# Sorting edge records on TensorE: fp32 one-hots with two fp32 values, blocks of 32, and one pair of scatters for two chunks

### What is the reference?

```python
support = layernorm(x) @ W.T + b                 # (6250, 256)
messages = support[dst] * edge_weight[:, None]   # 100,000 edges
x = x + segment_sum(messages, src)               # by src
# then: LSTM (hidden 256) over the layernormed rows, an argmax gate,
# prefix and suffix sums, and the residual
```

### Which lines change?

Records are permuted as fp32: `quad` holds, per record, packed index, weight, slot and column. A record's two values are no longer split. Blocks have 32 records, so 64 places. Two consecutive chunks (a pair, `m`) accumulate in one PSUM bank, and one copy and two scatters serve both. In the loop the copy is ScalarE's, and the permutation of a chunk comes after its eight tiles instead of in their middle. Positions are computed for pairs, so there are half as many row computations (`rows_of_blocks`). Beyond the sorting, the gate inputs of the recurrence are loaded into buffers of their own, and earlier.

```diff
-BLK = 16
+BLK = 32
+SUPERS = CHUNKS // 2
-        val = at(flat_c, 4096, EP, EC // 2, 6, 2, dt=bf16)
-        slot_b = at(flat_c, 6496, EP, EC, dt=bf16)
-        col_b = at(flat_c, 6896, EP, EC, dt=bf16)
+        quad = at(flat_c, 4096, EP, CHUNKS, 4, CC)
-        slot_h = at(flat_a, 4096, EP, 2, PAIRS, P, 2, dt=bf16)
-        col_h = at(flat_a, 6656, EP, 2, PAIRS, NPOS, 2, dt=bf16)
-        col_v = at(flat_a, 7296, EP, 2, PAIRS, 6, NPOS, 2, dt=bf16)
+        slot_h = at(flat_c, 7296, EP, 2, CC, P)
+        col_v = at(flat_a, 4096, EP, 2, CC, 2, NPOS)
+        col_h = at(flat_a, 9216, EP, CC, NPOS)
...
 # VectorE: values of the records (nine operations before)
+            link(V.scalar_tensor_tensor(quad[:, :, 0, :], columns(dst_sb), float(P), columns(slot_of), ALU.mult, ALU.add))
+            link(V.tensor_copy(quad[:, :, 1, :], columns(w_sb)))
...
             def build(k, q):
                 dve.wait_ge(permed, k + 1)
+                if isinstance(k, int):
+                    given = quad[:, k, :, :]
+                else:
+                    dve.wait_ge(val_p, k - (PORTIONS[0] - 1))
+                    given = bank[2 + q][0:EP, 0:4 * CC].rearrange("p (v c) -> p v c", v=4)
+                if not isinstance(k, int) or k > 0:
+                    dve.wait_ge(built, k)
+                s, c = (given[:, i, :].rearrange("p (c o) -> p c o", o=1) for i in (2, 3))
+                V.tensor_tensor(col_h, c.broadcast_to([EP, CC, NPOS]), several(iota[0:EP, 0:NPOS], CC), ALU.is_equal
                                 ).then_inc(col_r, 1)
+                V.tensor_tensor(slot_h[:, q], s.broadcast_to([EP, CC, P]), several(iota[0:EP, :], CC), ALU.is_equal)
                 dve.wait_ge(col_r, k + 1)
                 V.tensor_tensor(
+                    col_v[:, q], col_h.rearrange("p c (o n) -> p c o n", o=1).broadcast_to([EP, CC, 2, NPOS]),
+                    given[:, 0:2, :].rearrange("p v (c o) -> p c v o", o=1).broadcast_to([EP, CC, 2, NPOS]),
                     ALU.mult).then_inc(built, 1)
...
 # VectorE, first portion only
+            def copy_records(m):
+                dve.wait_ge(permed, 2 * m + 4)
+                if m >= 2:
+                    dve.wait_ge(scat, scattered(m - 1))
+                V.tensor_copy(stg_r[:, m % 2, :, :].rearrange("p g (r v) -> p v g r", v=2),
+                              bank[m % 2][:, 0:2 * NPOS].rearrange("p (v g r) -> p v g r", v=2, g=GRP)).then_inc(evac, 1)
...
                 for q in range(2):
                     build(it * 2 + (K0 + q), q)
                     tiles(0, it * RING + q * HALF, q * HALF, HALF)
-                    copy_records(it * 2 + (K0 + q), q, it * 32 + K0 // 2 * 32)
...
 # ScalarE, in the loop, after both halves' gather rows and values
+                copy_records(it + (M0 - 1))
+                stage_rows(it + (M0 - 1))
...
 # GpSimd, in the loop: gathers of both halves, then the pair's two scatters
                 for q in range(2):
                     gather_half(0, it * 2 + q, q, HALF)
-                    second_portion(it * 2 + (K0 - 2 + q), q, it * 2 + (q - 2),
-                                   it * 32 + (K0 // 2 - 1 + q) * 32)
+                second_portion(it + (M0 - 1))
...
 # TensorE
-            def permute(k, q):
+            def permute(k, q, free, b):
                 pe.wait_ge(built, k + 1)
-                pe.wait_ge(evac, k + 1)
+                if q == 0:
+                    pe.wait_ge(evac, free)
                 for c in range(CC):
-                    ins = mm(bank[q][:, 0:6 * NPOS], slot_h[:, q, c // 2, :, c % 2],
-                             col_v[:, q, c // 2, :, :, c % 2].rearrange("p k n -> p (k n)"), start=c == 0, stop=c == CC - 1)
+                    ins = mm(bank[b][:, 0:2 * NPOS], slot_h[:, q, c, :],
+                             col_v[:, q, c, :, :].rearrange("p v n -> p (v n)"),
+                             start=q == 0 and c == 0, stop=q == 1 and c == CC - 1)
                 ins.then_inc(permed, 1)
...
                         tile(it * RING + s, s, it + (s // RING + 1))
-                        if j == HALF // 2 - 1:
-                            permute(it * 2 + (K0 + q), q)
+                    permute(it * 2 + (K0 + q), q, it + (M0 + 2), 1)
...
 # SyncE: the recurrence's inputs go to buffers of their own
-                sp.dma_start(pr[:, q, 0:XC], xp_d[ds(row, 1), :, :].rearrange("o p n -> p (o n)")).then_inc(xp_l[q], 16)
+                sp.dma_start(taken_in[q].rearrange("p c k -> p (c k)"), xp_d[ds(row, 1), :, :].rearrange("o p n -> p (o n)")).then_inc(xp_l[q], 16)
...
 # TensorE, twice: the write that opens the recurrence's banks
-                ins = mm(bank[b][:, 0:4 * SEGS], ident, w_hh[:, 0, 0:4 * SEGS], start=True, stop=True)
+                ins = mm(bank[b][:, 0:4 * SEGS], rank_b[:], any_bits, start=True, stop=True)
```

More of the change, by code:

```diff
@@ L87, in build @@
         ident, iota, before, shift, ones = (consts[:, i, :] for i in range(5))
-        chunk_c = sb("chunk_consts", [CHUNKS, 2 * CHUNKS + 1])
-        earlier, same = (chunk_c[:, i * CHUNKS:(i + 1) * CHUNKS] for i in range(2))
-        first_p = chunk_c[:, 2 * CHUNKS:2 * CHUNKS + 1]
+        chunk_c = sb("chunk_consts", [CHUNKS, 5 * CHUNKS + 2])
+        earlier, same, both, half, col_pair = (chunk_c[:, i * CHUNKS:(i + 1) * CHUNKS] for i in range(5))
+        first_p = chunk_c[:, 5 * CHUNKS:5 * CHUNKS + 1]
+        my_pair = chunk_c[:, 5 * CHUNKS + 1:5 * CHUNKS + 2]
+        number_i = sb("pair_numbers_i", [CHUNKS, CHUNKS + 1], i32)
         leader = ident[0:CHUNKS, 0:PORTIONS[0] + 1:PORTIONS[0]]
         block_no = sb("block_no", [P, GRP])
-        slot_iota = sb("slot_iota", [P, PAIRS, P, 2], bf16)
         rank_b = sb("rank_b", [P, P], bf16)
@@ L115, in build @@
         table = sb("table", [1, TILES], i32)
-        where_b = sb("where_b", [P, CHUNKS, GRP], u32)
+        where_b = sb("where_b", [P, SUPERS, GRP], u32)
         stg_g = sb("stg_g", [P, 2, PACE], u32)
-        stg_i = sb("stg_i", [P, 2, GRP], u32)
+        stg_i = sb("stg_i", [P, GRP], u32)
         stg_r = sb("stg_r", [P, 2, GRP, 2 * BLK])
@@ L217, in build @@
         x1 = big_b[0:SEGS, :, :]
+        taken_in = [at(flat_c, 8192 + 1024 * q, P, 8, XW) for q in range(2)]
         gate_in = [pr[:, q, 0:XC].rearrange("p (c k) -> p c k", c=8) for q in range(2)]
@@ L230, in build @@
         rec_zero = sem("records_zeroed")
-        iota_r = sem("slot_iota_ready")
+        iota_r = sem("place_iota_ready")
         v = sem("vector_chain")
@@ L252, in build @@
         evac = sem("chunk_records_copied")
-        scat = [sem(f"blocks_added{i}") for i in range(2)]
+        scat = sem("blocks_added")
         gi_r = sem("block_rows_staged")
@@ L332, in raw, with scattered @@
             return pr[0:SEGS, t // STORED % 2, t % STORED * D:(t % STORED + 1) * D]
-        def scattered(n, q):
-            return 2 * 16 * ((n + 1 - q) // 2)
+        def scattered(m):
+            return m * (GRP * 16)
+        M0 = PORTIONS[0] // 2
         PARTS = ((0, 112), (112, SEGS))
@@ L387, in load_records @@
                 tiles = rec_d[p][0:NBLK[p], :].rearrange("(t b) k -> t (b k)", b=P // BLK)
-                for q in range(2):
-                    sp.wait_ge(scat[q], scattered(sum(PORTIONS[:p + 1]), q))
+                sp.wait_ge(scat, scattered(sum(PORTIONS[:p + 1]) // 2))
                 sp.dma_start(rect[:, 0:whole, :], tiles[0:whole * P, :].rearrange("(j t) k -> t j k", t=P)
@@ L412, in load_gate_input @@
             def load_gate_input(u, l, q):
-                for x in range(2):
-                    sp.wait_ge(seeded[x], u - 1)
+                if not isinstance(u, int) or u >= SEGL + 2:
+                    for x in range(2):
+                        sp.wait_ge(seeded[x], u - 1)
                 row = l if isinstance(l, int) else sp.snap(l)
-                sp.dma_start(pr[:, q, 0:XC], xp_d[ds(row, 1), :, :].rearrange("o p n -> p (o n)")).then_inc(xp_l[q], 16)
+                sp.dma_start(taken_in[q].rearrange("p c k -> p (c k)"), xp_d[ds(row, 1), :, :].rearrange("o p n -> p (o n)")).then_inc(xp_l[q], 16)
+            for q in range(2):
+                sp.wait_ge(st2[q], 16 * (SEGL // 2 - 1))
+                load_gate_input(SEGL + q, SEGL - LEAD + q, q)
             for q in range(2):
                 store_gate_input(SEGL - 2 + q, SEGL - 2 + q - LEAD, q)
+            for q in range(2):
                 sp.wait_ge(st2[q], 16 * (SEGL // 2))
-                load_gate_input(SEGL + q, SEGL - LEAD + q, q)
             with sp.Fori(SEGL // 2 + 1, WARM // 2) as it:
@@ L458, in _, with add_blocks @@
             pool.wait_ge(rec_zero, 32)
[L460 to L463, removed]
+            def add_blocks(p, m, q, rows):
+                pool.wait_ge(evac, m + 3)
+                if not isinstance(m, int) or m > 0:
+                    pool.wait_ge(scat, scattered(m))
                 pool.sem_inc(go, 1)
@@ L480, in _ @@
                 finish_support(t)
[L481 to L485, removed]
```

(120 more changed lines are left out.)

41 lines of the change are left out of this document (12 added, 29 removed).

### What did one profiled run look like?

The page is one execution under the profiler, slowest core; times in us unless marked ns, Lnnn a source line. Parts: engine busy times, 40 slices in busy tenths (PEclk is TensorE's granted clock), DMA queues, the critical chain, the costliest instruction groups (busy, mean ns, idle before and its releaser), DMA issues.

```text
span 1833.3 us, 34361 instructions
## 1 busy us (share of the span) xinstructions
PE 1382.2 (75%) x8625; PEld 1149.2 (63%) x8625; DVE 1370.8 (75%) x4150; ACT 542.8 (30%) x1869; POOL 1203.8 (66%) x1275
## 2 busy tenths in 40 slices
PE   5587744455445548988888888898898888999992
PEld 2345633444334433677777777777777778899992
DVE  7879778888898865677777777777777754566666
ACT  1112200000000000233333333333333346666661
POOL 0304867777777747777777777777777730377773
PEclk9778967777777765899999999999999999999996
DMA  8101243333333323444444444444444443333334
GB/s 212 26 23 36 43 143 74 77 81 78 74 79 79 74 54 105 129 138 139 139 137 139 139 137 138 139 138 138 138 137 138 138 132 114 114 114 114 114 113 141
DMA packets 77430, 202.26 MB, mean 110 GB/s; under 512 B 28529, under 2 KB 30790, under 8 KB 76517
## 3 DMA queue, kind: packets, MB, share of 16 engines
q0 software_dynamic: 53808, 116.85, 24.4%
q1 hardware_dynamic: 23584, 84.98, 14.2%
HBM read 160.49 MB, written 41.10 MB: 110 GB/s over the span
## 4 chain that ended last, share of the span: by engine, by line
PE 32%; DVE 23%; POOL 20%; issue 16%; DVEq 3%; DMA 3%; ACT 3%; SPq 0%; POOLq 0%; ACTq 0%
POOL big_a L525 18%; PE bank L1586 11%; PE bank L1560 7%; DVE big_a L979 7%; PE bank L1506 5%; PE bank L1535 4%; PE bank L1579 3%; DVEq L1054 2%; DVE big_c L1171 1%; ACT big_c L672 1%; DVE big_c L1176 1%; DVE listed L918 1%; ACT bank L665 1%; POOL record_scratch L466 1%; DMA big_a<-support_scratch,stg_g 1%
## 5 line engine op out<-in xcount | busy, mean ns | idle before, releaser
L525 POOL DMA_INDIRECT big_a<-support_scratch,stg_g x636 | 608.1, 956 | 207.7 <-issue 191.6
L1560 PE MATMUL bank<-big_a,big_c 128*125 128x256 f32 x1272 | 413.7, 416 | 86.1 <-issue 48.0
L1586 PE MATMUL bank<-big_c 128*128 128x125 f32 x3648 | 456.5, 277 | 26.9 <-DVE big_c L1176 23.8
L1586 PEld LDWEIGHTS bank<-big_c 128*128 128x128 f32 x3648 | 446.0, 192 | 48.5 <-issue 36.1
L1051 DVE TENSOR_TENSOR big_b<-big_b,bank 125x256 f32 x881 | 367.8, 417 | 120.8 <-PE bank L1560 70.7
L1045 DVE TENSOR_SCALAR big_c<-consts_sb,listed 128x125 f32<-128x125 f32 x881 | 320.8, 365 | 73.2 <-PE bank L1560 68.9
L1560 PEld LDWEIGHTS bank<-big_a,big_c 128*125 128x125 f32 x1272 | 201.1, 196 | 174.6 <-DVE big_c L1045 112.5
L495 POOL DMA_INDIRECT big_a<-support_scratch,stg_g x245 | 236.1, 963 | 82.6 <-issue 68.8
L1506 PE MATMUL bank<-big_a 125*128 125x192 bf16 x800 | 118.7, 330 | 214.2 <-DVE big_a L979 214.2
L1506 PEld LDWEIGHTS bank<-big_a 125*128 125x128 bf16 x800 | 99.4, 131 | 237.6 <-DVE big_a L979 229.3
L1579 PEld LDWEIGHTS bank<-xt,w_ih 128*128 128x128 f32 x1600 | 209.6, 192 | 11.2 <-ACT xt L581 0.7
(11 more groups left out here) (232 smaller groups left out, 1665.9 us busy)
## 6 DMA issues: line engine op xcount, KB each, us to landing
pr<-gate_input_scratch SPq DMA_DIRECT2D x64, 508.0 KB, 3.4
gate_input_scratch<-pr SPq DMA_DIRECT2D x50, 508.0 KB
big_a<-support_scratch,stg_g POOLq DMA_INDIRECT x881, 2.8
support_scratch<-pr SPq DMA_DIRECT2D x12, 448.0 KB
big_b<-in_x SPq DMA_DIRECT2D x2, 1904.0 KB
out<-big_a SPq DMA_DIRECT2D x2, 1456.0 KB
big_b<-in_x SPq DMA_DIRECT2D x1, 1792.0 KB
out<-big_a SPq DMA_DIRECT2D x1, 1344.0 KB
```

The costliest lines, as they stand in the source:

```text
L525: pool.indirect_dma_start(out=ring[:, s, :], out_offset=None, in_=sup_d, in_offset=bass.IndirectOffsetOnAxis(ap=stg_g[:, q, n:n + 1], axis ...
L1560: mm(bank[4 + s % PSR][0:SEGS, 0:D], oneh[:, s % HOTS, 0:SEGS], ring[:, s, :], start=True, stop=True).then_inc(prod, 1)
L1586: return mm(bank[b + x][:, c * SEGS:(c + 1) * SEGS], w_hh[:, k, g:g + P], h_s[:, q, k, :], start=False, stop=True, skip_group_check=True)
```

### How long did it take before?

| | |
|---|---|
| profiled execution, device time | 1835.06 us |
| its span | 1833.3 us |
| granted TensorE clock, mean of the span | 0.889 |
| PE / PEld busy | 1382.2 / 1149.2 us |
| DVE / ACT / POOL busy | 1370.8 / 542.8 / 1203.8 us |
| first ten chunks, first build to last record copy | 155.7 to 222.6 us |
| sorting loop with its five last tiles | 244.6 to 671.7 us |
| second list readable on TensorE | 679.1 us |
| recurrence alone | from about 1498.7 us |

### Faster or slower?

New time over old: 0.971, so faster.

The changed kernel takes 1783.67 us (median of 8 runs, 1780.68 to 1788.07) against 1838.19 us (median of 8, 1835.02 to 1839.45): ratio 0.971, 95% interval 0.9695 to 0.9725, some 54 us faster.

The account below looks back on a forecast made before the run. The prediction took GpSimd and VectorE, both full in the sorting loop, to bound the kernel there. Its terms, 54 - 6 - 5 + 3 = 46 us saved, gave 1790 us, between 1774 and 1814.

Parts of the forecast that it names:

- The main cause: Sorting loop: GpSimd (13.9 us a chunk) and VectorE are both full; the change brings them to 12.0 and 11.8 us.
- The step on TensorE's clock: Loop: forty fp32 permutation instructions, placed behind the tiles, keep TensorE busy and take 5.1 us at full clock.
- the sign: Whole kernel: faster with chance 0.93, the same 0.02, slower 0.05; with the clock at half it would end near 1862 us.
- The loop's term: Sorting loop: a period of about 12.4 us saves 1.8 us in each of 30 chunks, 54 us.
- The 5 us at the end: End of the sorting loop: the last permutation follows the last tiles, so the second portion's records come 5 us later.
- The term ahead of the loop: First ten chunks: builds go from about 4 to 7 us a chunk, less some savings, about 6 us later.
- four row computations, half of the spreading and the preparation: Ahead of the loop: savings set against the slower builds of the first ten chunks, leaving about 6 us of loss.
- The handover to the recurrence: Where the recurrence takes over: early loads of the gate inputs save 2 to 3 us.
- the sum: Whole kernel: gains and losses together, 54 - 6 - 5 + 3 = 46 us saved.

### Why was the prediction right, and which of its terms were off?

The prediction was 1790 us (1774 to 1814) and faster; the kernel took 1783.7 us, 54 us less than before.

**The main cause holds.** It said that in the sorting loop GpSimd (eight gathers and two scatters a chunk, 13.9 us) and VectorE were both full, and that the change relieves both. With the kernel before and one scatter a chunk in the loop (the second scatter's records left out), the time was 1840.0 us; with its permutation moved behind the tiles, 1835.4 us; with both, 1796.5 us (the kernel before took 1835.4 us beside these runs). With the changed kernel and only the sharing undone in the loop, so that each chunk has its own copy and two scatters, it was 1842.0 us. So the main cause of the gain is a sorting loop that is 60.9 us shorter: its period fell from 14.1 to 12.0 us because two full engines were relieved together: GpSimd by sharing two scatters between two chunks, VectorE by shorter fp32 builds (6.9 in place of 7.2 us, start to start), by handing the records to ScalarE (0.5 us) and by losing its wait for the permutation (46.7 us over the loop before, 0.8 us in 300 after). That VectorE needed its relief is shown; how it divides among the three is read from the traces, and no run took the shorter builds or ScalarE's copy alone.

**The step on TensorE's clock holds in the mean, not in every chunk.** The prediction expected that forty fp32 instructions behind the tiles keep the engine busy and run at the full clock. Nine of the fifteen permutations that start between 300 and 480 us took 4.6 us, at a clock of 1.00 where read, and the mean granted clock of the loop rose from 0.74 to 0.93. But in about one chunk of two the clock still fell after the gap under VectorE's build (1.00 over 324 to 328 us, 0.63 over 328 to 332 us), and the other six took 5.3 to 5.8 us. VectorE waited for neither kind. With the permutation put back into the middle of the tiles the kernel took 1930.6 us in one run, the permutation starting at a clock of 0.50 and taking 7.0 us. In the Trainium skill, "TensorE: Matmul & The Clock Gate", section "HAM oscillation — how this bites in real kernels", a wait repeated in every tile leaves each tile to start slow; that run's trace agrees, 0.50 after 6.4 us of idling. The changed kernel stands in between: behind gaps of 2.7 to 2.9 us the clock was still 1.00 in some periods and fell in others (0.63 over the next 4 us). Placement was therefore a part of the change on which the sign hung.

**The loop's term was too small.** It was 54 us from a period of 12.4 us, less 5 us because the last permutation follows the last tiles. The period was 12.0 us from first `col_v` to last and 11.9 us in the middle of the loop: the prediction had 12.0 us for GpSimd and 11.8 us for VectorE and took 12.4 us without naming a cause for the rest, which did not come. The 5 us at the end came to 0.4 us (last `col_v` to second list: 21.6 us before, 22.0 us after), as the last record copy stood behind the eight tiles in the kernel before too. From first build to second list the loop gave 60.9 us where 49 were forecast.

**The term ahead of the loop was too small as well.** It was 6 us; measured -3.3 + 17.3 = 14.0 us. That fp32 builds cost more there was right in size. VectorE's groups in the first ten chunks, before and after:

```profile
L979 DVE TENSOR_TENSOR big_a<-big_a,big_c 125x3840 bf16<-125x3840 bf16 x10 | 21.5, 2147 | 0.0
L973 DVE TENSOR_TENSOR big_a<-big_c,slot_iota 125x2560 bf16<-125x2560 bf16 x10 | 16.3, 1633 | 0.0
L968 DVE TENSOR_TENSOR big_a<-big_c,slot_iota 125x640 bf16<-125x640 bf16 x10 | 6.3, 634 | 0.0
```

```profile
L975 DVE TENSOR_TENSOR big_c<-big_c,consts_sb 125x2560 f32<-125x2560 f32 x10 | 28.7, 2867 | 0.0
L977 DVE TENSOR_TENSOR big_a<-big_a,big_c 125x2560 f32<-125x2560 f32 x10 | 28.7, 2866 | 0.0
L973 DVE TENSOR_TENSOR big_a<-big_c,consts_sb 125x1280 f32<-125x1280 f32 x10 | 15.5, 1548 | 0.1
```

4.4 us of builds a chunk became 7.3 us, 29 us in ten, as forecast. What was mis-sized is what the prediction took off these: it needed some 24 us from four row computations, half of the spreading and the preparation. The four row computations gave some 9 us (2.2 us or more each) and the shorter record copies about 2. The preparation and the spreading brought the first build forward by only 3.3 us: the spreading fell from 5.2 to 2.8 us, and the shorter preparation reached the end of VectorE's reductions as 0.9 us, while VectorE's wait for TensorE within them grew from 16.4 to 19.1 us. From the first build to the start of the last `col_v` VectorE needed 61.4 us before and 78.5 us after, 17.1 us more. The end adds next to nothing: from there to the loop's first build it was 27.5 us before and 27.7 us after. Some builds between 218 and 228 us took 3.34 us in place of 2.81; a similar slow spell is in the trace of before (3.01 in place of 1.48 us at 214 us), and its cause was not tried.

In the Trainium skill, "VectorE: DVE Perf Modes", section "What auto-detection actually checks", the doubled rate of a two-source operation needs every tensor to be 16-bit with a step of 1 or -1; the traces agree on the type. The 2560-element comparison took 1.48 us with bf16 operands in the first ten chunks (1.63 us in the mean, with the slow one), 2.82 us in the loop of before, where one operand is fp32 in PSUM, and 2.81 us in fp32 throughout. So in the loop that comparison cost the same in fp32, and `col_v` fell from 4.15 to 2.81 us with 2560 elements in place of 3840. Only the column comparison, which was bf16 in SBUF in the loop too, lost its fast rate there and doubled its places: 0.49 us before (the row below, 300 to 600 us), 1.49 us after.

```profile
L968 DVE TENSOR_TENSOR big_a<-big_c,slot_iota 125x640 bf16<-125x640 bf16 x22 | 10.7, 488 | 1.1
```

That is why the builds cost 29 us more ahead of the loop and, in sum, 0.3 us a chunk less inside it.

**The handover to the recurrence** gave 2.1 us of the 2 to 3 forecast; no run separates the early loads from the shorter write that opens the recurrence's banks. That the sum came close is in part luck, since two misses cancel: the loop gave 12 us more than forecast and the stage ahead of it cost 8 us more. -60.9 + 14.0 - 2.1 and small rests make 48.8 us between the two profiled executions, where 46 were forecast; the medians are 54 us apart.

### What carries over to other kernels?

Ask of a loop which engines are full by their own issue time, gaps included: with two at 14 us, relieving either one alone gave nothing (1840 and 1835 us) and both together 39 us. Before lengthening TensorE's part, look at where it stands: behind work that kept the engine busy it mostly took 4.6 us and hid under a build, between an idle stretch and a consumer the same instructions took 7.0 us in the open. And price a change of type operation by operation: the comparison that already read an fp32 operand in PSUM took 2.82 us before and 2.81 us after, the one that had been bf16 throughout went from 0.49 to 1.49 us, with twice the elements.

### What did the runs show of the hardware that was not expected?

GpSimd's scatter did not cost more for longer rows: it took 1595 ns with rows of 32 fp32 values and 1590 ns with rows of 64, and the gap ahead of each stayed 0.30 us. Other lengths were not tried.

With the permutation late but short (bf16, the kernel before), TensorE's granted clock over 300 to 600 us fell from 0.74 to 0.68, with 0.65 from 400 us on, and its tile instruction rose from 413 to 622 ns. With the longer fp32 permutation in the same place, in the changed kernel, it was 0.93 and 433 ns; with two scatters a chunk again beside the fp32 permutation, 0.88 and 452 ns. These kernels differ in their builds and record copies too, so this is a comparison and no isolation; but TensorE's other work was faster where it had more work in all.
